# Distance rows of a one-hot selection on TensorE: one product with a differenced selecting matrix in place of two products, in 10 of 12 places per tile

**Profiler page.** The page is one execution under the profiler, slowest core; times in us unless marked ns, Lnnn a source line. Parts: engine busy times, 40 slices in busy tenths (PEclk is TensorE's granted clock), DMA queues, the critical chain, the costliest instruction groups (busy, mean ns, idle before and its releaser), DMA issues.

```text
span 1233.4 us, 24470 instructions; the slowest of 8 cores (1225.8 to 1233.4 us)
## 1 busy us (share of the span) xinstructions
PE 1076.8 (87%) x8294; PEld 880.9 (71%) x8294; DVE 1069.7 (87%) x3548; ACT 672.3 (55%) x1624; POOL 866.9 (70%) x1160
## 2 busy tenths in 40 slices
PE   2557899999999899989999899989999898998973
PEld 2445777786778777877778777877778676876852
DVE  2888889999999989999999999998999998587348
ACT  1355563765655665756466565567376565763022
POOL 0035788787887878787887878777877888788400
PEclk9857798999999999999899998999999999999987
DMA  9310101010010101010110101010101101010440
GB/s 296 106 46 1 35 21 46 25 34 29 14 44 15 41 21 46 25 42 20 33 37 15 47 3 51 19 42 20 42 25 33 29 14 44 3 51 16 133 141 34
DMA packets 80989, 53.64 MB, mean 43 GB/s; under 512 B 51808, under 2 KB 77536, under 8 KB 80224
## 3 DMA queue, kind: packets, MB, share of 16 engines
q1 hardware_dynamic: 80864, 52.08, 14.9%
HBM read 41.77 MB, written 10.29 MB: 42 GB/s over the span
## 4 chain that ended last, share of the span: by engine, by line
PE 43%; DVE 37%; issue 7%; POOL 6%; ACT 5%; DMA 1%; DVEq 0%; SPq 0%; POOLq 0%; ACTq 0%
PE ps_f L1691 13%; PE ps_a L1691 10%; PE ps_h L1691 9%; PE ps_u L1691 8%; DVE ring L1668 5%; DVE t_kk L1651 4%; DVE ps_u L1657 3%; PE ps_s L1691 2%; DVE scores L1296 2%; DVE pairs L1282 2%; POOL t_dvk L775 2%; POOL zr L750 2%; DVE oh L1380 2%; DVE scores L1301 1%; DVE sel L1305 1%
## 5 line engine op out<-in xcount | busy, mean ns | idle before, releaser
L775 POOL TENSOR_TENSOR t_dvk<-ring,decay 128x384 f32<-128x384 f32 x256 | 231.9, 906 | 172.1 <-DVE ring L1668 172.1
L1691 PE MATMUL ps_u<-t_kk,cst 128*128 128x384 f32 x512 | 230.6, 533 | 62.0 <-DVE t_kk L1651 61.4
L1691 PEld LDWEIGHTS ps_f<-zr,cst 128*128 128x128 f32 x2048 | 242.8, 192 | 16.5 <-issue 2.1
L1691 PE MATMUL ps_f<-zr,cst 128*128 128x96 f32 x2048 | 246.2, 276 | 1.2 <-DVE zr L1425 1.2
L1657 DVE TENSOR_TENSOR ps_u<-ps_u,behind 128x384 f32<-128x384 f32 x256 | 142.3, 556 | 74.9 <-PE ps_u L1691 74.3
L750 POOL TENSOR_TENSOR zr<-ring,r_t 128x256 f32<-128x256 f32 x252 | 198.8, 803 | 0.0
L781 POOL TENSOR_TENSOR t_dvk<-t_dvk,vk 128x128 f32<-128x128 f32 x256 | 160.6, 627 | 24.8 <-POOL t_dvk L775 0.9
L882 ACT ACTIVATE oh_a<-iota_e,neg_hi 80x128 f16<-80x128 f16 x512 | 162.0, 388 | 0.0
L1691 PEld LDWEIGHTS ps_u<-t_kk,cst 128*128 128x128 f32 x512 | 84.4, 195 | 98.0 <-DVE t_kk L1651 87.6
L1691 PEld LDWEIGHTS ps_h<-xh,wdown 128*128 128x128 f32 x1024 | 132.5, 205 | 14.9 <-ACT gh L1024 3.0
L1651 DVE TENSOR_TENSOR t_kk<-ring,ps_k 128x384 f32<-128x384 f32 x256 | 139.7, 546 | 3.8
(11 more groups left out here) (272 smaller groups left out, 1962.3 us busy)
## 6 DMA issues: line engine op xcount, KB each, us to landing
vk<-v_scratch SPq DMA_DIRECT2D x128, 128.0 KB
x_in<-in_x SPq DMA_DIRECT2D x16, 256.0 KB, 3.3
wdown<-in_down SPq DMA_DIRECT2D x1, 4096.0 KB, 25.8
wup<-in_up SPq DMA_DIRECT2D x1, 4096.0 KB, 37.2
wdown<-kept SPq DMA_DIRECT2D x3, 960.0 KB, 9.1
cst<-in_params SPq DMA_DIRECT2D x1, 2651.5 KB, 11.8
kept_v<-xxx SPq DMA_DIRECT2D x16, 128.0 KB, 1.9
kept<-yr SPq DMA_DIRECT2D x30, 64.0 KB, 2.0
```

The costliest lines, as they stand in the source:

```text
L775: gp.tensor_tensor(v(t_dvk, 0, *STATE), state_after(j - 1), of_step(decay[turn.par], j), ALU.mult).then_inc(s_pd, 1)
L1691: return te.matmul(o, lhs, rhs, start=first, stop=last)
```

**Starting point.**

| what | value |
|---|---|
| median of 3 runs | 1233.74 us (1232.84 to 1234.47) |
| profiled execution, its own time | 1235.13 us |
| its span, slowest core | 1233.4 us |
| mean granted TensorE clock, slowest core | 0.936 |
| PE (TensorE matmul) busy | 1076.8 us, 87% |
| DVE (VectorE) busy | 1069.7 us, 87% |
| POOL (GpSimd) busy | 866.9 us, 70% |
| ACT (ScalarE) busy | 672.3 us, 55% |
| chain that ended last | PE 43%, DVE 37%, issue 7%, POOL 6%, ACT 5% |

**Computes.**

```python
xn = _layernorm(x, axis=-1)
s = recurrent_attention(xn)            # scan: S = S*exp(w) + sab*b + v*k
...
s1 = einsum('bshd,nd->bshn', q1, K1); s2 = einsum('bshd,nd->bshn', q2, K2)
v1, i1 = top_k(s1, 10); v2, i2 = top_k(s2, 10)
vals, best = top_k(all pairs v1 + v2, 10)
expert_idx = (i1 * 64 + i2)[best]
h = gelu(einsum('bsd,bshkd->bshk', x, W_down[expert_idx]), approximate=False) * softmax(vals)
g = silu(einsum('bshk,bshkd->bsd', h, W_up[expert_idx]))
x = x + s * g
```

**Patch.** A fifth small matrix `change16` is made once at the start: column m of the identity minus column m - 4. The first quarter of a chunk sequence in a bank (part 0 of chunk 3, and part 0 of chunk 5) takes the two products as before. Every other quarter leaves the bank as it is and adds one product, of `hif16` with four columns of `change16`, which turns the places of tokens m - 4 into those of tokens m. The ramp stays in the bank. The numbers are small integers, so that the sums are exact.

```diff
+        change16 = sb("change16", P, F16)
...
             ve.tensor_copy(ident16[:, :], c_("ident", 0, (1, P)))
+            ve.tensor_tensor(v(change16, 4, (1, P - 4)), c_("ident", 4, (1, P - 4)), c_("ident", 0, (1, P - 4)), ALU.subtract)
             ve.tensor_scalar(less_one16[:, :], c_("ident", 0, (0, SEL)), -1.0, None, ALU.mult)
...
                 need(pe, s_taken, len(DISTANCES_AT) * u + quarter)
                 o = v(distance_bank(k), 0, (1, 512), n=SEL)
-                mm(o, hif16[:, :], v(ident16, k * CH + 4 * part, (1, 4), (0, P)), True, False)
-                mm(o, less_one16[:, :], v(iota_e16, 0, (0, 4), (2, P)), False, True).then_inc(s_dist, 1)
+                if part == 0 and (k == FAR_CHUNKS[0] or distance_bank(k) is not distance_bank(k - 1)):
+                    mm(o, hif16[:, :], v(ident16, k * CH, (1, 4), (0, P)), True, False)
+                    i = mm(o, less_one16[:, :], v(iota_e16, 0, (0, 4), (2, P)), False, True)
+                else:
+                    i = te.matmul(o, hif16[:, :], v(change16, k * CH + 4 * part, (1, 4), (0, P)), start=False, stop=True,
+                                  skip_group_check=True)
+                i.then_inc(s_dist, 1)
```

**Estimate beforehand.** TensorE and VectorE were both taken as nearly full in steps 10 to 18, the chain mostly over TensorE. 1233.7 - 6.7 (chain) + 0.2 (subtraction) = 1227.2, told as 1227.5 us, range 1222 to 1232.5.

**After the run.** Change in run time: -1.1%.

The changed kernel takes 1220.54 us (median of 4 runs, 1218.26 to 1221.75) against 1233.29 us (median of 4 runs, 1231.72 to 1234.47) before: a ratio of 0.9894 with a 95% interval of 0.9882 to 0.9907, or 12.75 us less. The forecast was 1227.5 us, with a range that ended at 1222. The direction was right, and the forecast gain was half of what came; the result lies outside the range. In some executions of these kernels the cores of one die ran at a lower granted clock and took 2% to 6% longer; the ratios and their intervals here leave such executions out.

The account below looks back on a forecast made before the run.

Parts of the forecast that it names:

- What the chain gains: Steps 10 to 18 of each tile: four later quarters shorten the chain by 0.84 us per tile, 6.7 us over 8.
- What the length of a removed product is: Distance products on TensorE: each one taken out frees 0.21 us and lets ScalarE read the bank 0.21 us sooner.
- The subtraction added at the start: One VectorE subtraction at the start of the kernel adds an estimated 0.2 us.
- What VectorE absorbs: Early distance quarters: TensorE will soon wait for VectorE's scan step, which eats what was saved there.
- 1.8 us per tile is the most that can come back: Distance stretch: VectorE waits for TensorE only 0.3 us at the scan step and 1.5 us at the projection.
- The clock as the risk of a slower kernel: Chain's TensorE share, 530 us: clock falling from 0.936 to 0.915 adds 12 us, ending near 1239 us; slower: chance 0.04.

**Why the prediction was right on the chain and wrong in its size.**

The measured outcome, 12.75 us less (1233.29 to 1220.54 us, ratio 0.9894), has two causes of about the same size. The removed products shortened the chain at full clock by 0.88 us per tile, about 6.6 us in all (in the last of the 8 tiles only 0.45 us). The rest, about 6 us, comes through TensorE's clock: each tile spent 8.2 us in low stretches (half clock, 1.2 GHz) before and 3.9 us after (mean of tiles 2 to 7 on 8 cores), since the shorter tile moved the places where they fall, and the low stretch at step 12 of the tile's 32 cost 1.10 us with double products and 0.28 us with single ones. A tile became 2.15 us shorter on the mean of the cores, and the profiled executions 14.5 us; the 12.75 us are of the slowest core of each execution.

- **What the chain gains.** The forecast carried four of the ten removed products over the chain, at 0.21 us each, 0.84 us per tile. Measured at full clock: step 16 fell from 3.50 to 3.20 us and step 19 from 4.90 to 4.32 us, 0.88 us together. With only the last three products of a tile removed, step 19 alone had its whole 0.59 us; with only the first seven removed, step 16 had its whole 0.30 us, and step 19 0.38 us. This term was right in size. That four was the number to carry is in part luck: the chain of that stretch held six pairs, and the gains of the two groups of products overlap instead of adding up.
- **What the length of a removed product is.** The second product of a pair started 0.21 us after the first, and three products removed from the last chunk gave 0.59 us. The Trainium skill, "TensorE: Matmul & The Clock Gate", "Back-to-back issue gap", gives N/2.4 + 2.5 ns as the isolated gap of one matmul at full clock, an estimate of 0.216 us for 512 columns. By that, the trace's 0.21 us agrees. The subtraction added at the start took 0.28 us, against an estimated 0.2 us.
- **What VectorE absorbs.** The forecast said that TensorE would soon wait for VectorE's scan step, which eats what was saved in the early quarters. It does: at the scan product in step 16 TensorE now waits 0.28 us for VectorE, VectorE's own 0.3 us wait is gone, and its wait at the projection fell from 1.5 to 0.9 us. The chain went from TensorE 43% and VectorE 37% to 33% and 46%.
- **The step that failed: "1.8 us per tile is the most that can come back".** The bound was read from VectorE's waits in one stretch of one tile, and taken for all tiles. The tile measured 2.15 us of gain. VectorE waited 1.8 us for TensorE there. In the next tile of the same core it waited 2.8 us in the same steps, 12 to 19, and another 1.3 us at step 26. The tile that was read ran steps 12 and 13 at full clock (4.36 us for step 13); four in six tiles of the kernel before did not (5.10 us). And the stretch ended before step 26, where a low stretch of 6.8 us made ten products of 2.3 us last 4.64 us. The sum had no term for the clock at all. In it belonged 1.27 us per tile: 0.46 us at step 13, 0.04 us at step 15, 0.20 us at step 16 and 0.56 us at steps 26 to 28.
- **Where the 1.27 us come from.** The 0.56 us at steps 26 to 28 are where the low stretches fall, for the instructions there are the same in both kernels. The 0.70 us at steps 13 to 16 have two sources that multiply: the low stretch at step 12 came in 8 of 48 tiles instead of 33, and cost 0.28 us instead of 1.10 us. Worked out from these numbers, either alone would have given an estimated 0.6 us of the 0.70 us: fewer low stretches at the old cost 0.57 us, the old number of them at the new cost 0.56 us.
- **The clock as the risk of a slower kernel.** The forecast named the clock, but with the wrong sign: a leaner TensorE would bring it down from 0.936. It rose, on the mean of the 8 cores from 0.935 to 0.946.

That where the low stretches fall goes with the length of the tile, and not with the lean products, is shown by two kernels with the same idle work added in steps 4 to 7, 2.20 us per tile in both. The changed kernel grew by 2.93 us, since its half clock rose from 3.9 to 6.5 us per tile with every lean product in place. The kernel before grew by only 1.43 us, since its half clock fell from 8.2 to 4.7 us with no product removed. Between these two the change was worth 0.65 us per tile in tiles 2 to 7 instead of 2.15 us. The traces without added work say the same: the steps up to 12 are equal to 0.01 us in both kernels, and yet the low stretch at step 12 is there in 33 of 48 tiles of one and in 8 of 48 of the other. And in the kernels without added work, those with double and with single products alike, a low stretch in step 25 that began up to 1.85 us after the start of the step lasted 6.8 us, and a later one 3.4 us; the change moved all but 2 of 45 to the later side, and the work added to the changed kernel moved 38 of 44 back. What brings the clock down at a given place was not settled: TensorE waits 1.95 us for the scan product ahead of step 12's products whether a low stretch follows or not. Seven tile lengths from 133.3 to 139.6 us were measured, too few to foretell from them at which length a kernel gains or loses.

**What to carry to other kernels.**

Where a program has a loop of fixed length that goes into TensorE's lower clock at the same few places, a change in the loop's length moves the low stretches, and can give or take as much as the change itself: here 0.56 us of 2.15 us per tile came from that alone, and 0.70 us from that and the removed products together. Before the sum, read the granted clock and the length of the same step in several turns of the loop, and not in one; a step that comes in two lengths with the same instructions is a term of the sum. And to judge such a change, split the gain by steps, and set steps at full clock beside steps at full clock: the 0.88 us stood in both kernels that had the whole change, with and without added work; of the rest most was lost again with 2.2 us of added work per tile (0.65 us were left of 2.15 us, with step 26 slower by 0.53 us).

**What the runs showed of the hardware.**

- Tiles of one program on one core took turns between three lengths, 136.2, 135.2 and 134.9 us, with 10.2, 6.8 and 6.8 us of half clock, while in tiles 3 to 6 the steps that the low stretches do not reach were equal to 0.04 us. The Trainium skill, "TensorE: Matmul & The Clock Gate", "What's actually happening", says that the monitor behind the gate runs freely and is not reset when a kernel starts. A sequence of tiles of one program with different low stretches agrees with it; no run here shows the monitor itself.
- A low stretch costs by where it falls. At step 12 it cost 0.73 us in step 13 and 0.3 us in step 16, which ran at full clock three steps later, where the distance quarters had two products; with one product it cost 0.28 us in step 13 and nothing in step 16. The 6.8 us one at step 25 made steps 26 and 27 take 9.4 us (5.58 + 3.81), and a 3.4 us one at the same place 8.4 us (4.23 + 4.15), as much as no low stretch at all (4.23 + 4.15).
- Work added on two engines at once cost 4.23 us per tile where VectorE's share of it was counted at 2.4 us, and 2.20 us where it was counted at 1.65 us, in a part of the tile where TensorE and VectorE were both 99% busy without it (steps 4 to 7 of tile 4 on core 1).
- Adding a product to a bank that holds an earlier, closed sum was listed no longer than starting one: a median of 379 ns, against 379 and 389 ns in the two banks.
